# The last batch's store as two stores of 64 partitions on two queues, in a gated attention and feed-forward block

## The chip, the cores and the metric

One core of one Trainium2 chip runs the whole program in one launch. The metric is the device time of one execution in microseconds; before the change it is 62.48 us, the median of three runs (62.22 to 64.01).

The core's engines are PE (TensorE, matmuls), DVE (VectorE), ACT (ScalarE), POOL (GpSimd) and SP (SyncE, which here only issues DMAs). A DMA is issued by an engine's sequencer (SPq is SP's, ACTq is ScalarE's) and its packets are carried out by the core's 16 DMA engines.

## The reference

B = 8 batches of D = 128 rows and N = 256 columns, in float32. It is a gated cross attention with a sigmoid, followed by a gated feed-forward layer whose weights are rounded to three levels.

```python
x = x + jnp.tanh(g_xattn[0]) * xattn(_layernorm(x), ctx, ctx)
x = x + jnp.tanh(g_ffn[0]) * ffn(_layernorm(x), w1, b1, w2, b2)

def xattn(Q, K, V):                                  # (8, 128, 256) each
    s = jax.nn.sigmoid(jnp.einsum('bdn,bdm->bnm', Q, K) / sqrt(128))
    return jnp.einsum('bvn,bnm->bvm', V, s)

def ffn(x, w1, b1, w2, b2):                          # w1 (1024, 256), w2 (256, 1024)
    h = jnp.einsum('bsd,fd->bsf', x, _bit_quant(w1)) + b1
    return jnp.einsum('bsf,df->bsd', jax.nn.gelu(h), _bit_quant(w2)) + b2
```

## The kernel before, in words

The kernel is written by hand for each engine: each has its own list of instructions, in program order, and engines wait for each other on counting semaphores. A batch is one tile of 128 partitions by 256 columns (128 KB, rows of 1 KB).

SP first issues twelve loads: the activations in nine (`load`, line 171), the two halves of `w1` (lines 181, 182) and `w2` (line 184). ScalarE issues one small load at the start, 16 columns with the gates and the bias (line 298). Then the batches run through layer norm (DVE, POOL), scores and values (PE lines 544 and 557, with ACT's tanh at line 314), the residual `x1` (DVE line 415), the second layer norm, transposes (PE line 579), the up projection in sixteen units (`up`, PE line 592), the GELU and its remainder (ACT lines 341 and 344, DVE line 458) and the down projection (`down`, PE line 612, 16 matmuls for each batch).

The end of every batch is this: when `down(b)` has finished, DVE's `residual2(b)` (line 465) writes `out_sb[:, b, :]` and raises `out_done` by one; SP waits for `out_done` to reach b + 1 and issues the store of the batch (line 187), which raises `stored` by 16 when it has landed. There are eight such stores, in the order of the batches. The last three `down` follow one another on PE with nothing else in between, and `residual2(7)` is the last instruction of DVE. At the very end SP waits until `stored` is 128 (line 188); behind it stands only the barrier of all engines that ends the program (line 55 in the profile, a line of a helper).

ScalarE's list ends with `gelu(15)`, whose last instructions are those of lines 341 and 344; behind them stands only the barrier. The sequencers of all five engines take part in it.

Of the kernel before, what the change touches and what calls it, by code (L numbers as in the profile page):

```python
# [11 lines left out]
P = 128  # L12
# [3 lines left out]
def flamingo_gated_block(  # L16
# [6 lines left out]
    B, D, N = out.shape  # L23
# [31 lines left out]
    with ExitStack() as stack:  # L55
        def sb(name, shape, dt=F32):
            return stack.enter_context(nc.sbuf_tensor(name, shape, dt))

        def sem(name):
            return stack.enter_context(nc.semaphore(name))  # L60
# [16 lines left out]
        def cT_of(b):  # L77
            return a_sb[:, c_at[b] + N:c_at[b] + 2 * N]

        def b1_of(j):  # L80
            return a_sb[:, 2 + j:3 + j]
# [41 lines left out]
        out_sb = sb("out_sb", [P, B, N])  # L123
# [8 lines left out]
        def bank_of(name):  # L132
            return ring[at[name] % NB]
# [23 lines left out]
        b2g_done, x1b_done, o_done, out_done, stored = (  # L157
            sem("b2g_done"), sem("x1b_done"), sem("o_done"), sem("out_done"), sem("stored"))

        out_dram = out.rearrange("b d n -> d b n")  # L160

        def batch_wait(engine, b):

            engine.wait_ge(b_in[min(b - 2, 4)], 16)
# [3 lines left out]
        @block.sync  # L168
        def _(sp):
            def load(c0, c1, done):  # L170
                sp.dma_start(a_sb[:, c0:c1], acts[:, c0:c1]).then_inc(done, 16)  # L171

            load(HDR, HDR + N, x_in[0])
            load(HDR + N, HDR + 2 * N, x_in[1])
            load(HDR + 2 * N, HDR + 3 * N, c_in[0])
            load(HDR + 3 * N, HDR + 6 * N, c_in[1])
            load(HDR + 6 * N, HDR + 9 * N, b_in[0])
            load(HDR + 9 * N, HDR + 12 * N, b_in[1])
            load(HDR + 12 * N, HDR + 15 * N, b_in[2])
            load(HDR + 15 * N, HDR + 18 * N, b_in[3])  # L180
            sp.dma_start(w1_sb[:, 0:HALF], w1[:, 0:HALF]).then_inc(w1_in[0], 16)  # L181
            sp.dma_start(w1_sb[:, HALF:WCOLS], w1[:, HALF:WCOLS]).then_inc(w1_in[1], 16)  # L182
            load(HDR + 18 * N, HDR + 24 * N, b_in[4])
            sp.dma_start(w2_sb[:, :], w2).then_inc(w2_in, 16)
            for b in range(B):
                sp.wait_ge(out_done, b + 1)
                sp.dma_start(out_dram[:, b, :], out_sb[:, b, :]).then_inc(stored, 16)
            sp.wait_ge(stored, 16 * B)

        @block.gpsimd  # L190
        def _(pool):
# [104 lines left out]
        @block.scalar  # L296
        def _(act_e):
            act_e.dma_start(a_sb[:, 0:HDR], acts[:, 0:HDR]).then_inc(head_in, 16)
            nc.scalar.preload_act_table(ACT.Gelu)

            def scale_cT(b):
                if b < 2:
                    act_e.wait_ge(c_in[1], 16)
                else:
                    batch_wait(act_e, b)
                act_e.wait_ge(tgh_done, 1)
                nc.scalar.activation(cTs[:, b, :, :], cT_of(b).rearrange("p (c v) -> p c v", c=NC), ACT.Copy,
                                     scale=tgh[:, 0:1]).then_inc(cts_done, 1)

            def tanh(b):  # L310
                act_e.wait_ge(scores_done, b + 1)
                if b >= PR:
                    act_e.wait_ge(pv_done, b - PR + 1)
                nc.scalar.activation(probs[:, b % PR, :, 0:N], score_ps[b % 2][:, :].rearrange("p (c m) -> p c m", c=NC),  # L314
                                     ACT.Tanh, scale=0.5 * SM_SCALE).then_inc(tanh_done, 1)

            def abs_sum(i, h):
                if i == 0:
                    act_e.wait_ge(w1_in[h], 16)
                else:  # L320
                    act_e.wait_ge(w2_in, 16)
                if 2 * i + h > 0:
                    act_e.wait_ge(abs_done, 2 * i + h)
                w_flat = (w1_sb, w2_sb)[i]
                nc.scalar.activation(w_abs[:, :], w_flat[:, h * HALF:(h + 1) * HALF], ACT.Abs,  # L325
                                     accum_out=row_abs[:, i, h:h + 1]).then_inc(abs_done, 1)

            def z_hi(k):
                act_e.wait_ge(z_tr, k + 1)
                nc.scalar.activation(zT_hi[:, :, 2 * k * D:(2 * k + 2) * D],  # L330
                                     bank_of(f"T{k}")[:, :].rearrange("p (c t) -> p c t", c=NC),
                                     ACT.Copy).then_inc(zhi_done, 1)

            def gelu(u):

                a, e, slots = units[u]
                n = (e - a) * D
                act_e.wait_ge(h_done, u + 1)
                h = bank_of(f"U{u}")
                for i, j in enumerate(slots):  # L340
                    nc.scalar.activation(act_hi[:, u, i * n:(i + 1) * n], h[:, i * n:(i + 1) * n], ACT.Gelu,  # L341
                                         bias=b1_of(j), scale=-1.0)
                for i, j in enumerate(slots):
                    op = nc.scalar.activation(h[:, i * n:(i + 1) * n], h[:, i * n:(i + 1) * n], ACT.Gelu,  # L344
                                              bias=b1_of(j), scale=-1.0)
                op.then_inc(gelu_done, 1)

            def gates_tanh():
                act_e.wait_ge(head_in, 16)
                nc.scalar.activation(tg[:, :], gates, ACT.Tanh).then_inc(tg_done, 1)  # L350

            gates_tanh()
            scale_cT(0)
            tanh(0)
            scale_cT(1)
            tanh(1)
            scale_cT(2)
            scale_cT(3)
            tanh(2)
            scale_cT(4)  # L360
            scale_cT(5)
            abs_sum(0, 0)
            tanh(3)
            abs_sum(0, 1)
            tanh(4)
            abs_sum(1, 0)
            tanh(5)
            abs_sum(1, 1)
            z_hi(0)
            tanh(6)  # L370
            scale_cT(6)
            tanh(7)
            scale_cT(7)
            gelu(0)
            z_hi(1)
            gelu(1)
            gelu(2)
            gelu(3)
            gelu(4)
            gelu(5)  # L380
            gelu(6)
            z_hi(2)
            gelu(7)
            gelu(8)
            z_hi(3)
            gelu(9)
            gelu(10)
            gelu(11)
            gelu(12)
            gelu(13)  # L390
            gelu(14)
            gelu(15)

        @block.vector
        def _(dve):
# [309 lines left out]
```

## Time and profile before

| | us |
|---|---|
| median of 3 runs | 62.48 (62.22, 62.48, 64.01) |
| the profiled execution, device time | 62.04 |
| its span, first to last instruction | 60.1 |
| busy PE / PE weight loads | 52.7 / 45.9 |
| busy ACT / DVE / POOL | 39.3 / 37.2 / 36.0 |
| granted TensorE clock | 1.000 |
| last store: issued | 58.02 to 58.35 |

The profile is one execution; times in it count from its first instruction. The device time of that execution is 1.94 us more than its span, and 0.44 us less than the median of the three runs. Busy times overlap, since the engines run beside each other: the end is set by the chain of work that ended last. The view of windows gives the busy time of each engine in a stretch, the share of time in which the 16 DMA engines are busy, and what they move in GB/s. "To landing" is the time from the start of a DMA's issue to its completion.

### The profile page before, as it was taken

To read this page: it belongs to the slowest core of one execution; us is meant where nothing else is said; L and a number is where in the kernel's file an instruction comes from. 1 tells how busy PE (TensorE), PEld (TensorE's weight loads), DVE (VectorE), ACT (ScalarE), POOL (GpSimd) and SP (SyncE) were. 2 spreads that over 40 slices of the span, in tenths; PEclk is the share of its full clock that TensorE was granted. 3 is DMA by queue.
4 is the path that set the end of the run, shared out by engine and by line. 5 is a ranking of instruction groups with operands and counts; after the bars stand their busy time and mean duration, and the time that the engine had idled before them with its cause. 6 is when DMAs were issued, how large, how long until landed. Compare 5 with 4: busy or idle time off the path is not lost.

```text
span 60.1 us, 1089 instructions
## 1 busy us (share of the span) xinstructions
PE 52.7 (88%) x349; PEld 45.9 (76%) x349; DVE 37.2 (62%) x81; ACT 39.3 (65%) x94; POOL 36.0 (60%) x64
## 2 busy tenths in 40 slices
PE   2999986999980996899999899999999999999920
PEld 0434745776850885899999799999999999999910
DVE  1074357891999399697979995738476408840330
ACT  2610791889319969989999929499989999200000
POOL 6047068889789989999998998999900000000000
PEclk9999999999999999999999999999999999999999
DMA  0879999999920000000000000002003100222012
GB/s 0 192 174 372 366 394 321 360 443 433 429 98 0 0 0 5 5 0 11 0 0 5 0 0 0 0 0 87 11 0 125 49 0 0 87 87 87 33 55 87
DMA packets 3029, 6.49 MB, mean 108 GB/s; under 512 B 464, under 2 KB 1872, under 8 KB 2896
## 3 DMA queue, kind: packets, MB, share of 16 engines
q1 hardware_dynamic: 2880, 6.42, 29.9%
q8 instruction: 2, 0.03, 0.2%
q10 hardware_dynamic: 144, 0.01, 0.2%
q14 instruction: 3, 0.02, 0.1%
HBM read 5.38 MB, written 1.05 MB: 107 GB/s over the span
## 4 chain that ended last, share of the span: by engine, by line
PE 40%; POOL 22%; DMA 16%; SPq 8%; DVE 6%; issue 4%; POOLq 0%; DVEq 0%
PE bank L612 26%; DMA a_sb<-in_acts 16%; PE bank L592 13%; POOL large L250 12%; SPq L171 6%; POOL q_sb L215 5%; POOL z_sb L244 3%; DVE w2q L446 2%; PE bank L579 1%; DVE stats L403 1%; DVE out_sb L465 1%; SPq L181 1%; SPq L182 1%; DVE x L415 1%; DVE mv L405 1%
## 5 line engine op out<-in xcount | busy, mean ns | idle before, releaser
L592 PE MATMUL bank<-zT_hi,w1q 128*128 128x256 f32 x64 | 16.1, 292 | 0.0
L612 PE MATMUL bank<-w2q,act_hi 128*128 128x256 f32 x64 | 15.7, 285 | 0.2 <-DVE x L415 0.2
L612 PE MATMUL bank<-w2q,act_lo 128*128 128x256 f32 x64 | 15.5, 283 | 0.0
L592 PE MATMUL bank<-zT_lo,w1q 128*128 128x256 f32 x64 | 15.4, 280 | 0.0
L341 ACT ACTIVATE act_hi<-bank,a_sb 128x256 fp32r<-128x256 f32 x32 | 13.9, 508 | 1.4 <-PE bank L592 1.2
L344 ACT ACTIVATE bank<-bank,a_sb 128x256 f32<-128x256 f32 x32 | 13.7, 494 | 0.0
L458 DVE TENSOR_TENSOR act_lo<-bank,act_hi 128x512 fp32r<-128x512 f32 x16 | 10.8, 684 | 4.3 <-ACT bank L344 4.1
L612 PEld LDWEIGHTS bank<-w2q,act_hi 128*128 128x128 f32 x64 | 12.1, 189 | 0.4 <-issue 0.4
L612 PEld LDWEIGHTS bank<-w2q,act_lo 128*128 128x128 f32 x64 | 12.1, 190 | 0.0
L592 PEld LDWEIGHTS bank<-zT_hi,w1q 128*128 128x128 f32 x64 | 12.1, 188 | 0.1
L592 PEld LDWEIGHTS bank<-zT_lo,w1q 128*128 128x128 f32 x64 | 12.1, 188 | 0.1
L557 PE MATMUL bank<-probs,cTs 128*128 128x258 f32 x32 | 8.4, 391 | 1.7 <-ACT probs L314 1.7
L544 PE MATMUL bank<-a_sb,q_sb 128*128 128x256 f32 x32 | 8.7, 408 | 1.0 <-POOL q_sb L215 0.9
L544 PEld LDWEIGHTS bank<-a_sb,q_sb 128*128 128x128 f32 x32 | 6.0, 202 | 3.2 <-POOL q_sb L215 1.4
L557 PEld LDWEIGHTS bank<-probs,cTs 128*128 128x128 f32 x32 | 5.6, 190 | 3.2 <-ACT probs L314 2.6
L465 DVE SCALAR_TENSOR_TENSOR out_sb<-bank,ntg,x1b 128x256 f32<-128x256 f32 x8 | 3.8, 482 | 6.4 <-PE bank L612 5.9
L250 POOL TENSOR_SCALAR large<-w_sb,thr 128x1024 bf16<-128x1024 f32 x2 | 7.4, 3702 | 0.0
L403 DVE BATCH_NORM_STATS2 stats<-a_sb 128x6 f32<-128x256 f32 x8 | 3.4, 419 | 5.2 <-DMA a_sb<-in_acts 5.2
L314 ACT ACTIVATE probs<-bank 128x512 f32<-128x512 f32 x8 | 4.8, 594 | 2.7 <-PE bank L544 2.6
L256 POOL TENSOR_TENSOR x1b<-x,b2g 128x256 f32<-128x256 f32 x8 | 5.7, 748 | 0.0
L325 ACT ACTIVATE w_abs<-w_sb 128x1024 bf16<-128x1024 f32 x4 | 4.2, 1049 | 2.3 <-DMA w_sb<-in_w 2.3
L215 POOL TENSOR_SCALAR q_sb<-a_sb,neg_mean,rstd 128x256 f32<-128x256 f32 x6 | 5.4, 897 | 0.4
(42 smaller groups left out, 59.5 us busy)
## 6 DMA issues: line engine op xcount, KB each, us to landing
a_sb<-in_acts SPq DMA_DIRECT2D x5, 384.0 KB, 5.3
w_sb<-in_w SPq DMA_DIRECT2D x1, 1152.0 KB, 11.4
w_sb<-in_w SPq DMA_DIRECT2D x2, 512.0 KB, 7.6
out_x<-out_sb SPq DMA_DIRECT2D x8, 128.0 KB, 1.7
a_sb<-in_acts SPq DMA_DIRECT2D x1, 768.0 KB, 9.4
a_sb<-in_acts SPq DMA_DIRECT2D x3, 128.0 KB, 2.5
a_sb<-in_acts ACTq DMA_DIRECT2D x1, 8.0 KB, 2.7
```

The lines of the kernel that those rows point to most:

```text
L215: nc.gpsimd.tensor_scalar(q_sb[:, b, :], x_of(b), neg_mean1[:, b:b + 1], rstd1[:, b:b + 1], ALU.add, ALU.mult).then_inc(q_pool, 1)
L250: nc.gpsimd.tensor_scalar(large[:, 2 + h, :], w2_sb[:, h * HALF:(h + 1) * HALF], thr[:, 1:2], 1.0, ALU.is_gt, ALU.mult).then_inc(large_poo ...
L256: nc.gpsimd.tensor_tensor(x1b[:, b, :], x1[:, b, :], b2g[:, :], ALU.add).then_inc(x1b_done, 1)
L314: nc.scalar.activation(probs[:, b % PR, :, 0:N], score_ps[b % 2][:, :].rearrange("p (c m) -> p c m", c=NC), ACT.Tanh, scale=0.5 * SM_SCALE ...
L341: nc.scalar.activation(act_hi[:, u, i * n:(i + 1) * n], h[:, i * n:(i + 1) * n], ACT.Gelu, bias=b1_of(j), scale=-1.0)
L344: op = nc.scalar.activation(h[:, i * n:(i + 1) * n], h[:, i * n:(i + 1) * n], ACT.Gelu, bias=b1_of(j), scale=-1.0)
L458: nc.vector.tensor_tensor(act_lo[:, u, :], bank_of(f"U{u}")[:, :], act_hi[:, u, :].bitcast(F32), ALU.subtract).then_inc(lo_done, 1)
L465: nc.vector.scalar_tensor_tensor(out=out_sb[:, b, :], in0=o_ps[b % 2][:, 0:N], scalar=ntg[:, 0:1], in1=x1b[:, b, :], op0=ALU.mult, op1=ALU ...
L544: mm = nc.tensor.matmul(score_ps[b % 2][:, c * N:(c + 1) * N], q_sb[:, b, c * P:(c + 1) * P], c_of(b), start=True, stop=True)
L557: mm = nc.tensor.matmul(pv_ps[b % 2][:, 0:MW], cTs[:, b, c, :], probs[:, b % PR, c, :], start=(c == 0), stop=(c == NC - 1))
L592: mm = nc.tensor.matmul(bank_of(f"U{u}")[:, i * n:(i + 1) * n], w1q[:, j, c, :], part[:, c, a * D:e * D], start=(c == 0 and k == 0), stop= ...
L612: mm = nc.tensor.matmul(o_ps[b % 2][:, 0:N], part[:, first_unit[g] + u, col:col + D], w2q[:, j, :], start=(j == 0 and k == 0), stop=(j == ...
```

## The change

The first seven stores stay as they were. The eighth, that of batch 7, is written as two DMAs: partitions 0 to 63 from SP, partitions 64 to 127 from ScalarE. Each waits for `out_done` to reach 8, and each raises `stored` by 16, so the last wait of SP is for 144 in place of 128. ScalarE's DMA stands behind `gelu(15)`.

```diff
-            for b in range(B):
+            for b in range(B - 1):
                 sp.wait_ge(out_done, b + 1)
                 sp.dma_start(out_dram[:, b, :], out_sb[:, b, :]).then_inc(stored, 16)
-            sp.wait_ge(stored, 16 * B)
+
+            sp.wait_ge(out_done, B)
+            sp.dma_start(out_dram[0:P // 2, B - 1, :], out_sb[0:P // 2, B - 1, :]).then_inc(stored, 16)
+            sp.wait_ge(stored, 16 * (B + 1))
...
             gelu(15)
+            act_e.wait_ge(out_done, B)
+            act_e.dma_start(out_dram[P // 2:P, B - 1, :], out_sb[P // 2:P, B - 1, :]).then_inc(stored, 16)
```

The end of SP's list, as one piece of the difference (`out_x` is the output in memory, `in_acts` and `in_w` are inputs, line 55 is the closing barrier; line numbers behind the change are a few higher than before):

```order
 L171 DMA a_sb<-in_acts 128x1536
 L184 DMA w_sb<-in_w 128x2304
-L187 DMA out_x<-out_sb 128x256 [waits out_done] x8
+L187 DMA out_x<-out_sb 128x256 [waits out_done] x7
+L190 DMA out_x<-out_sb 64x256 [waits out_done]
 L55 UNCONDITIONAL_BRANCH [waits stored]
```

One of the eight full stores has become a store of 64 partitions at the same place; nothing else on SP's list moved.

The end of ScalarE's list before, from the last matmul unit but one (`act_hi` and `bank` are written by the GELU):

```order
L341 ACTIVATE act_hi<-bank,a_sb 128x256
L344 ACTIVATE bank<-bank,a_sb 128x256 x2
L341 ACTIVATE act_hi<-bank,a_sb 128x256 [waits h_done]
L341 ACTIVATE act_hi<-bank,a_sb 128x256
L344 ACTIVATE bank<-bank,a_sb 128x256 x2
L55 UNCONDITIONAL_BRANCH
```

and now (the same instructions, three lines further down):

```order
L347 ACTIVATE bank<-bank,a_sb 128x256 x2
L344 ACTIVATE act_hi<-bank,a_sb 128x256 [waits h_done]
L344 ACTIVATE act_hi<-bank,a_sb 128x256
L347 ACTIVATE bank<-bank,a_sb 128x256 x2
L397 DMA out_x<-out_sb 64x256 [waits out_done]
L55 UNCONDITIONAL_BRANCH
```

The one new row, with its wait, stands between the last GELU and the closing barrier. The lists of PE, DVE and POOL hold the same instructions in the same order as before.

## Rows read from the trace of the kernel before

**Rows 1.** The page: span, and the chain that ended last, by engine.

```profile
span 60.1 us, 1089 instructions
...
PE 40%; POOL 22%; DMA 16%; SPq 8%; DVE 6%; issue 4%; POOLq 0%; DVEq 0%
```

**Rows 2.** The chain in order of time, its end: start us, us, what.

```profile
47.87 9.61 PE bank L612 x80
...
57.50 0.48 DVE out_sb L465
```

**Rows 3.** SP's queue, what it waited for: us in total, times, longest.

```profile
SPq L187 <- DVE out_sb L465: 48.5, 7, 33.0
SPq L55 <- DMA out_x<-out_sb: 1.4, 1, 1.4
```

**Rows 4.** Timeline of the last 3 us: start us, us, engine, line, operation.

```profile
57.50 0.48 DVE L465 SCALAR_TENSOR_TENSOR out_sb<-bank,ntg,x1b 128x256 f32<-128x256 f32 x1 [1.44 <-PE bank L612]
58.02 0.33 SPq L187 DMA_DIRECT2D out_x<-out_sb  x1
```

**Rows 5.** Windows at the last store: stretch, us, engines, clock, DMA share, GB/s.

```profile
58.00:58.80 0.80, 0.00 (x0) 0.00 (x0) 0.00 (x0) 0.00 (x0) 0.00 (x0) 1.00 0.00 0
58.80:59.40 0.60, 0.00 (x0) 0.00 (x0) 0.00 (x0) 0.00 (x0) 0.00 (x0) 1.00 0.65 219
59.40:60.10 0.70, 0.00 (x0) 0.00 (x0) 0.00 (x0) 0.00 (x0) 0.00 (x0) 1.00 0.00 0
```

**Rows 6.** Line 55, the closing barrier: durations ns min/median/max, first and last start.

```profile
L55 SPq COMPARE_BRANCH  x1: 33/33/33, 59.7 to 59.7; - x1
L55 SPq EVENT_SEMAPHORE  x1: 17/17/17, 60.0 to 60.0; - x1
...
L55 PEldq EVENT_SEMAPHORE  x1: 51/51/51, 60.1 to 60.1; - x1
```

**Rows 7.** Timeline of ScalarE from 50 us on: its last instructions.

```profile
50.59 0.95 ACT L344 ACTIVATE bank<-bank,a_sb 128x256 f32<-128x256 f32 x2
```

**Rows 8.** Line 187, the eight stores: issue ns min/median/max, time to landing.

```profile
L187 SPq DMA_DIRECT2D out_x<-out_sb x8: 332/333/428, 39.9 to 58.0; - x8
...
DMA to landing us min/median/max: 1.7/1.7/1.8
```

**Rows 9.** Tile in_acts, stretch 0 to 1 us: the two queues' first loads.

```profile
L298 ACTq DMA_DIRECT2D a_sb<-in_acts x1: 396/396/396, 0.7 to 0.7; - x1
L171 SPq DMA_DIRECT2D a_sb<-in_acts x1: 382/382/382, 0.7 to 0.7; - x1
...
DMA to landing us min/median/max: 2.5/2.6/2.7
```

**Rows 10.** Timelines at the program's start: SP's queue and ScalarE's.

```profile
0.72 0.38 SPq L171 DMA_DIRECT2D a_sb<-in_acts  x1
...
0.72 0.40 ACTq L298 DMA_DIRECT2D a_sb<-in_acts  x1
```

**Rows 11.** Line 187, the stores of batches 1 and 2, back to back.

```profile
L187 SPq DMA_DIRECT2D out_x<-out_sb x2: 344/386/428, 45.1 to 45.5; - x2
...
DMA to landing us min/median/max: 1.7/1.8/1.8
```

**Rows 12.** Windows at these two stores, columns as in rows 5.

```profile
45.80:46.35 0.55, 0.55 (x7) 0.55 (x6) 0.55 (x1) 0.55 (x3) 0.00 (x0) 1.00 0.70 235
46.35:46.90 0.55, 0.55 (x7) 0.55 (x7) 0.07 (x1) 0.55 (x3) 0.00 (x0) 1.00 0.72 242
```

**Rows 13.** The page: DMA queues (q1 is SP's, q10 ScalarE's) and issues by size.

```profile
q1 hardware_dynamic: 2880, 6.42, 29.9%
...
q10 hardware_dynamic: 144, 0.01, 0.2%
...
a_sb<-in_acts SPq DMA_DIRECT2D x5, 384.0 KB, 5.3
...
a_sb<-in_acts SPq DMA_DIRECT2D x3, 128.0 KB, 2.5
a_sb<-in_acts ACTq DMA_DIRECT2D x1, 8.0 KB, 2.7
```

**Rows 14.** DMA view of 57.6 to 60.1 us: the last store's packets.

```profile
DMA packets 144, 0.13 MB, mean 52 GB/s; under 512 B 16, under 2 KB 144, under 8 KB 144
```

## The prediction

> **What bounds the kernel now.** I read the page first, for the span and for the chain that ended last, then the end of that chain in order of time, then what SP's queue waited for, and last the windows around the last store. The page puts the span at 60.1 us [rows 1]. From 47.87 us on the chain is 80 matmuls of the down projection, then the residual of batch 7 on DVE, 57.50 to 57.98 us [rows 2]. Behind it stands only the tail: 0.04 us to SP's wake-up, an issue of 0.33 us from 58.02 us on [rows 4], then 1.4 us in which SP waits for the store to land [rows 3], then the barrier, which begins with SP's branch at 59.7 us and ends with PE's semaphore at 60.1 us [rows 6].
>
> The reader is to see that 2.1 of the 60.1 us come after the last arithmetic, that the change touches these 2.1 us and nothing else, and what they are made of. The windows give it: from 58.0 to 58.8 us no DMA engine is busy; from 58.8 to 59.4 us they move the batch, at a busy share of 0.65, which is 0.39 us for each engine; from 59.4 us on they are idle again [rows 5]. So of the 1.7 us from issue to landing [rows 8], 0.8 us pass ahead of the first packet, about 0.55 us go to the data, and about 0.35 us lie between the last packet and SP's branch at 59.7 us. Only the middle piece is certain to have anything to do with the number of rows.
>
> **The change part by part.**
>
> SP's store of 64 partitions in place of 128. It starts at the same moment. Does its issue get shorter? The eight stores take 0.332 to 0.428 us to issue, with 0.333 us as the median [rows 8], and every DMA of this kernel has 128 partitions, so no row shows an issue with fewer. Bounds: if the issue goes with the rows it takes 0.17 us less; if it does not, nothing. The loads of 384 KB and of 128 KB have the same 128 rows, and the load of 8 KB on ScalarE's queue, with a 16th of the bytes, still took 0.40 us [rows 10, 13]: bytes do not set it, rows may. I take 0, since the piece that ends last will be the other half.
>
> ScalarE's store of 64 partitions. Its last activations end at 51.54 us [rows 7], 6.4 us before `out_done` reaches 8, so the new wait holds nobody: behind it on ScalarE stands only the barrier, which waits for SP anyway. That cover would have to shrink by 6.4 us before GELU delayed the store. The only issue on this queue in the trace took 0.396 us [rows 9] against 0.333 us for a store on SP: +0.06 us. It could also be as quick as SP's (0) or as slow as the slowest store (0.428 us, +0.10).
>
> The two issues side by side. The trace has this case once: at 0.72 us both queues issue at the same moment, and take 0.38 and 0.40 us [rows 10]. Had one waited for the other, its issue would have read about 0.7 us. So they overlap, and I add nothing. The bound on the other side is one whole issue, +0.33 us. The Trainium skill ("Perfetto Trace Analysis", DMA Instruction — HWDGE) says that the descriptor generator is locked for exclusive use, and that the reported time of an issue includes the wait for that lock. By that rule the second half would begin its descriptors when the first has made its own; the pair at 0.72 us does not bear it out for whole issues, though a lock held for a part of them could hide in these numbers.
>
> The data. Before, the last store is 144 packets: 128 rows and 16 small ones, one completion for each of the 16 DMA engines [rows 14]. That is 8 rows for each engine in 0.39 us of busy time [rows 5]. The change leaves 128 rows of 1 KB for the same 16 engines. If each half is spread over all 16, each engine gets 4 rows from either queue; if each half goes to 8 engines, each of these gets 8 rows. Either way the most loaded engine has 8 rows, 0.39 us. So the price is 0. At best the two queues would feed an engine at once and halve the 0.55 us, a gain of 0.27 us; but the engines are already at a busy share of 0.65 over the whole stretch, ramps included, so there is at most a third of it to win, 0.2 us. Bound: -0.2 us.
>
> The completions. There are now two DMAs and 32 completion packets in place of 16. All of queue 10's 144 packets before (9 for each engine) took 0.2% of 60.1 us, 0.12 us for each engine [rows 13], so one more small packet costs 0.01 us. The 0.35 us between the last packet and SP's branch stay, since the two halves' completions run beside each other: 0. SP's wait for 144 ends with the later half.
>
> The rest. The seven stores ahead, their issue and everything on PE, DVE and POOL are the same, and no other wait reads `stored`. The barrier starts from SP as before: 0.
>
> Sum: +0.06 (ScalarE's slower issue) + 0.01 (completion packets) = +0.07 us. Against the profiled execution: span 60.1 + 1.94 us around it = 62.04 us, and 62.11 us after. Its time lies 0.44 us under the median of the three runs, 62.48 us; the same +0.07 us on the median gives **62.55 us**.
>
> The Trainium skill ("DMA: Bandwidth & Descriptors", Rules for kernel authors) speaks against this very edit: of two transfers to disjoint partition halves it says "Don't bother — they serialize", since both halves spray across the same 16 engines. Read as a statement on the data, it makes the price of the data 0, as the rows do; read as one transfer after the other, it is the second rival below. No run so far shows which.
>
> **The rivals.**
>
> 1. *The halves really are quicker.* The issue goes with rows (-0.17 us) and the data overlap better (-0.2 us), on both queues. Together with +0.07 us this gives -0.3 us: 62.2 us. For it: 0.8 us pass ahead of the first packet [rows 5], and nothing shows that they are fixed. Against it: 8 KB took no less time to land (2.7 us) than 128 KB did (2.5 us) [rows 13]. That is 0.5%, far from 2%.
>
> 2. *One half goes after the other.* The nearest rows are the stores of batches 1 and 2, which SP issued 0.4 us apart [rows 11]. Their data come in two blocks of 0.55 us, one behind the other [rows 12], and the second landed (45.5 + 1.8) - (45.1 + 1.7) = 0.5 us after the first. For two halves on two queues this gives +0.33 us (one issue) to +0.5 us: 62.8 to 63.0 us. Against it are the overlapping issues at 0.72 us [rows 10].
>
> 3. *ScalarE's queue is slow* — the one that ends on the other side. Its only DMA took 2.7 us to land with 8 KB [rows 9]. Against the 2.5 us of SP's first loads that is +0.2 us; against the 1.7 us of a store it would be +1.0 us if it were a property of the queue and not of loads at the start: 62.7 to 63.5 us. SP's wait goes to the later half, so all of it would show. To be slower by 2% it has to reach 1.25 us, so it would need a little more still than the worst reading of the row, for instance a first use after 57 us of rest. Against it: SP's loads beside it are slow too, so the 2.7 us belongs to the load.
>
> **How the numbers follow.** A measurement of this kernel can tell some 2% from no change, which is 1.25 us here; everything above is smaller. Chances: the forecast (within -0.1 to +0.2 us) 0.70; rival 1, 0.12; rival 2, 0.12; rival 3, 0.06, of which 0.02 beyond 1.25 us. The range takes in rivals 1 and 2, each with the bounds of its row, and the scatter between executions (62.04 to 62.48 us of three of the four that I have; the fourth is 64.01 us): 62.05 to 63.2 us. Slower by over 2%: 0.02 from rival 3 and 0.01 for a scatter such as the 64.01 us, together 0.03. Faster by over 2% would need to take 1.25 us off a tail of 2.1 us of which at most 0.37 us is in question: 0.01. The rest, 0.96, is no change.
>
> **What would show it.** In the profile after: an issue on ScalarE's queue at about 58.02 us, within 0.02 us of SP's; if it begins or ends 0.3 us later, rival 2. Issue of 0.33 us on SP and 0.33 to 0.43 us on ScalarE; about 0.17 us on either would speak for rival 1. In the windows the DMA engines are busy from 58.8 to 59.4 us in one block; two blocks, or an end past 59.6 us, would be rival 2. Both halves land 1.6 to 1.8 us after issue; 2.0 us or more on ScalarE's would be rival 3. Queue 10 goes from 144 to 224 packets and queue 1 from 2880 to 2816, since 64 rows and 16 completions move to the one and 64 rows leave the other. SP's wait ahead of the barrier stays 1.4 us, give or take 0.1 us. The prediction fails if the tail from the residual's end to the span's end, 2.1 us, moves by more than 0.2 us, or if anything ahead of 57.5 us moves with the change.

## The result and the profile after

The changed kernel takes 62.86 us, the median of 20 runs (62.38 to 64.34), against 62.30 us for the kernel before in 20 runs beside it (61.99 to 64.01). The ratio of the fast executions (a few of either kernel run longer, at a lower granted clock, and are left out) is 1.0074, 95% interval 1.005 to 1.0098: about 0.46 us slower, well under 2%, and clear of the scatter. The forecast was 62.55 us, or +0.07 us.

First, the profiled execution of the changed kernel is 61.6 us long, 1.5 us more than before, and two thirds of that are not the change. The chain in order of time shows where (start us, us, what):

```profile
5.70 10.54 DMA a_sb<-in_acts
...
58.50 0.48 DVE out_sb L470
```

The residual of batch 7 begins 1.0 us later than in [rows 2], and the loads at the start, which the change does not touch, landed in 10.54 us; in the profile before, the page's issue table has 9.4 us for this load. A second profile of the same kernel, taken later, shows that this is scatter between executions (same view):

```profile
5.80 9.32 DMA a_sb<-in_acts
...
57.55 0.48 DVE out_sb L470
```

So only what follows the residual counts: from its end to the end of the span. Before, that was 60.1 - 57.98 = 2.12 us. After, it is 61.6 - 58.98 = 2.62 us in the first profile and 60.7 - 58.03 = 2.67 us in the second: 0.50 and 0.55 us more. I call this stretch the tail. Five other kernels below that end with one whole store (the whole store on ScalarE, and the probes of pairs, of single stores, of loads and of six more heights) have tails of 2.13 to 2.17 us, so 0.5 us is far outside its scatter.

What the tail now holds, first as the timeline of the changed kernel (start us, us, engine, line, operation); it answers to [rows 4]:

```profile
58.50 0.48 DVE L470 SCALAR_TENSOR_TENSOR out_sb<-bank,ntg,x1b 128x256 f32<-128x256 f32 x1 [1.44 <-PE bank L617]
59.02 0.53 SPq L190 DMA_DIRECT2D out_x<-out_sb  x1
59.02 0.55 ACTq L397 DMA_DIRECT2D out_x<-out_sb  x1
```

Both halves start at the same moment, 0.04 us behind the residual, as the change says. But an issue that took 0.33 us for 128 partitions takes 0.53 and 0.55 us for 64. The page's queues and issues by size (packets, MB, share of 16 engines; KB each, us to landing) answer to [rows 13] and [rows 8]:

```profile
q1 hardware_dynamic: 2816, 6.36, 29.5%
q10 hardware_dynamic: 224, 0.07, 0.6%
...
out_x<-out_sb SPq DMA_DIRECT2D x7, 128.0 KB, 1.7
...
out_x<-out_sb SPq DMA_DIRECT2D x1, 64.0 KB, 2.0
out_x<-out_sb ACTq DMA_DIRECT2D x1, 64.0 KB, 2.2
```

Half of the bytes land later than the whole did: 2.0 and 2.2 us after issue (2.0 and 2.3 us in the second profile), against 1.7 us. Last, the windows of the second profile from the issue on (stretch, us, engines, clock, DMA share, GB/s), which answer to [rows 5]:

```profile
58.10:58.90 0.80, 0.00 (x0) 0.00 (x0) 0.00 (x0) 0.00 (x0) 0.00 (x0) 1.00 0.00 0
58.90:59.20 0.30, 0.00 (x0) 0.00 (x0) 0.00 (x0) 0.00 (x0) 0.00 (x0) 1.00 0.00 0
59.20:60.00 0.80, 0.00 (x0) 0.00 (x0) 0.00 (x0) 0.00 (x0) 0.00 (x0) 1.00 0.70 164
60.00:60.70 0.70, 0.00 (x0) 0.00 (x0) 0.00 (x0) 0.00 (x0) 0.00 (x0) 1.00 0.00 0
```

The reader is to see two changes. The silence ahead of the first packet is 1.1 us long in place of 0.8 us, and the same 128 KB then take 0.8 us in place of 0.6 us, at 164 in place of 219 GB/s. What follows the data is 0.7 us as before. 0.3 and 0.2 us are the 0.5 us of the tail.

### The profile page after: what moved, and what is told of

It is laid out like the page before. It is cut to its first block, busy times and chain, and to the rows that moved or that the text cites. A ratio compares the mean times of both kernels' runs of the same rounds, so it can differ in the third digit from the quotient of the medians.

```text
span 61.6 us, 1090 instructions
## 1 busy us (share of the span) xinstructions
PE 52.7 (85%) x349; PEld 45.9 (74%) x349; DVE 37.3 (60%) x81; ACT 39.3 (64%) x94; POOL 35.7 (58%) x64
## 3 DMA queue, kind: packets, MB, share of 16 engines
q1 hardware_dynamic: 2816, 6.36, 29.5%
## 4 chain that ended last, share of the span: by engine, by line
PE 39%; POOL 22%; DMA 17%; SPq 7%; DVE 5%; issue 4%; POOLq 0%; DVEq 0%
PE bank L617 25%; DMA a_sb<-in_acts 17%; PE bank L597 12%; POOL large L253 12%; SPq L171 6%; POOL q_sb L218 5%; POOL z_sb L247 3%; DVE w2q L451 2%; PE bank L584 1%; DVE stats L408 1%; SPq L182 1%; DVE out_sb L470 1%; SPq L181 1%; DVE x L420 1%; DVE mv L410 1%
## 5 line engine op out<-in xcount | busy, mean ns | idle before, releaser
L310 ACT ACTIVATE cTs<-a_sb,tgh 128x256 f32<-128x256 f32 x8 | 3.9, 502 | 2.8 <-DMA a_sb<-in_acts 2.8
```

## The experiments

Two theories stood against each other from the start, and a third beside them. **A**: two DMAs issued at the same moment share something and stretch each other. **B**: a DMA of 64 partitions is slower to issue than one of 128, wherever it stands. **C**: ScalarE's queue is slow. The stores of batches 0 to 6 are waited for by nothing but the end, so most questions could be put there, several in one kernel, with batch 7 stored whole by SP as before. Edits with "wait" and "store" in them are written in short.

### Pairs: rows, columns, and both halves on one queue

```diff
+ sp: wait out_done 5; store [0:64, 4, :]          act: wait out_done 5; store [64:128, 4, :]
+ sp: wait out_done 6; store [:, 5, 0:128]         act: wait out_done 6; store [:, 5, 128:256]
+ sp: wait out_done 7; store [0:64, 6, :]; store [64:128, 6, :]
```

> The store of batch 7 is whole and on SP again. Three earlier stores, which nothing waits for, are cut in two: batch 4 by rows (64 partitions on SP, 64 on ScalarE, at the same moment, as in the changed kernel), batch 5 by columns (128 partitions by 128 columns on each queue, same moment), batch 6 by rows with both halves on SP, one after the other. Theory A (two issues at the same moment share one generator of descriptors and stretch each other): batch 4 and batch 5 both show issues of 0.5 us or more on both queues and landings of 2.0 to 2.2 us; batch 6 shows issues of at most 0.43 us and a first landing of 1.7 us. Theory B (a DMA of 64 partitions is issued more slowly than one of 128): batch 4 and batch 6 show 0.5 us each, batch 5 shows 0.33 us. Theory C (ScalarE's queue is slow): only ScalarE's issues are long, SP's stay at 0.33 us. The tail after 57.5 us is 2.1 us by every theory, as before the change.

The stores of this kernel, by line (issue ns min/median/max, first and last start us); lines 189 and 404 are the rows of batch 4, 191 and 406 the columns of batch 5, 193 and 194 the two halves on SP, 197 the whole batch 7:

```profile
L189 SPq DMA_DIRECT2D out_x<-out_sb x1: 525/525/525, 52.6 to 52.6; - x1
L404 ACTq DMA_DIRECT2D out_x<-out_sb x1: 549/549/549, 52.6 to 52.6; - x1
L191 SPq DMA_DIRECT2D out_x<-out_sb x1: 338/338/338, 54.5 to 54.5; - x1
L406 ACTq DMA_DIRECT2D out_x<-out_sb x1: 374/374/374, 54.5 to 54.5; - x1
L193 SPq DMA_DIRECT2D out_x<-out_sb x1: 472/472/472, 56.5 to 56.5; - x1
L194 SPq DMA_DIRECT2D out_x<-out_sb x1: 597/597/597, 57.0 to 57.0; - x1
L197 SPq DMA_DIRECT2D out_x<-out_sb x1: 337/337/337, 58.4 to 58.4; - x1
```

The pair by rows repeats the changed kernel to within 0.003 us on either queue. The pair by columns is issued at the same moment too and takes 0.34 and 0.37 us; and the two halves on one queue, with nobody beside them, take 0.47 and 0.60 us. So the long issue belongs to the 64 partitions and not to the company (B). Landings were 2.0 and 2.2 us by rows, 1.6 and 1.8 us by columns, 1.9 and 2.1 us for the two halves on one queue. The queue's share of these last two, in the window from 56.4 to 59.0 us, reads (packets, MB, share of 16 engines):

```profile
q1 hardware_dynamic: 160, 0.13, 22.3%
```

That is 0.58 us for each engine, against 0.39 us for as many rows in one store ([rows 5]).

### Each alone

```diff
+ act: wait out_done 5; store [:, 4, :]            (whole, nobody beside it)
+ sp: wait out_done 6; store [0:64, 5, :]          act: wait; 1 us activation; store [64:128, 5, :]
+ sp: wait out_done 7; store [0:112, 6, :]         act: wait out_done 7; store [112:128, 6, :]
```

> The store of batch 7 is whole and on SP again. Batch 4 is stored whole by ScalarE alone; batch 5 by rows, SP's half at once and ScalarE's half 1.2 to 1.4 us later, behind an activation of 1 us that computes nothing of use, so that each half is issued alone; batch 6 as 112 partitions on SP and 16 on ScalarE at the same moment. Theory A: all three lone issues take 0.33 to 0.43 us and land in 1.6 to 1.8 us, those of ScalarE too; in batch 6 both issues are stretched, SP's to 0.4 us or more, and the less the smaller the partner is if the price goes with the rows. Theory B: the lone halves take 0.5 us. Theory C: ScalarE's whole store takes 0.5 us or lands in over 2 us.

```profile
L401 ACTq DMA_DIRECT2D out_x<-out_sb x1: 357/357/357, 52.7 to 52.7; - x1
L189 SPq DMA_DIRECT2D out_x<-out_sb x1: 526/526/526, 54.6 to 54.6; - x1
L406 ACTq DMA_DIRECT2D out_x<-out_sb x1: 527/527/527, 55.7 to 55.7; - x1
L191 SPq DMA_DIRECT2D out_x<-out_sb x1: 352/352/352, 56.6 to 56.6; - x1
L408 ACTq DMA_DIRECT2D out_x<-out_sb x1: 382/382/382, 56.6 to 56.6; - x1
```

Columns as above. 64 partitions take 0.526 us on SP and 0.527 us on ScalarE with no other issue running, and land in 2.0 us on either. ScalarE's whole store takes 0.357 us and lands in 1.7 us, which is what SP does, so C falls. The last pair brought what I had not looked for: ScalarE's 16 partitions, 16 KB, landed in 2.0 us beside SP's 112, which landed in 1.7 us. That points to something of A, though not in the issue; but no run has 16 partitions alone, so this pair does not tell company from height.

### Loads, whole stores, and a small delay

```diff
+ sp: wait out_done 5; load 128x256                act: wait out_done 5; load 128x16
+ sp: wait out_done 6; store [:, 4, :]             act: wait out_done 6; store [:, 5, :]
+ sp: wait out_done 7; store [0:64, 6, :]          act: wait; 0.2 us activation; store [64:128, 6, :]
```

> The store of batch 7 is whole and on SP again. When batch 4 is ready, two loads that nothing uses start at the same moment, the same two shapes as at the program's start (128 by 256 on SP, 128 by 16 on ScalarE). When batch 5 is ready, batch 4 is stored whole by SP and batch 5 whole by ScalarE at the same moment. Batch 6 is stored by rows, ScalarE's half behind a small activation of about 0.2 us. Theory A in the form in which only stores collide: the loads take 0.38 to 0.40 us, as at the start; in the form in which the start was a special case, both are 0.5 us or more. The whole stores at the same moment: 0.5 us or more on both, landing 2.2 us or more. The pair with the 0.2 us delay: both issues stretched less than in the changed kernel. Theory B expects the whole stores at 0.33 us and the halves at 0.5 us whatever the delay. Theory C expects only ScalarE's to be long.

```profile
L192 SPq DMA_DIRECT2D out_x<-out_sb x1: 333/333/333, 54.3 to 54.3; - x1
L406 ACTq DMA_DIRECT2D out_x<-out_sb x1: 374/374/374, 54.3 to 54.3; - x1
L194 SPq DMA_DIRECT2D out_x<-out_sb x1: 526/526/526, 56.2 to 56.2; - x1
L411 ACTq DMA_DIRECT2D out_x<-out_sb x1: 530/530/530, 56.4 to 56.4; - x1
```

Two whole stores at the same moment: 0.333 and 0.374 us, no stretch on SP and 0.02 us on ScalarE (0.357 us alone). They landed in 1.9 and 2.1 us, where one alone takes 1.7 us. The loads took 0.340 and 0.373 us and landed in 2.0 and 2.3 us. With ScalarE's half 0.24 us behind SP's, both landed in 2.0 us, where at the same moment ScalarE's takes 2.2 us: the pair ends at 0.24 + 2.0 = 2.24 us either way. So a second DMA at the same moment is held up by about 0.2 us behind its issue, and waiting these 0.2 us first costs nothing more.

### The whole store on ScalarE's queue

```diff
-            for b in range(B):                     (SP)
+            for b in range(B - 1):
+            act_e.wait_ge(out_done, B)
+            act_e.dma_start(out_dram[:, B - 1, :], out_sb[:, B - 1, :]).then_inc(stored, 16)
```

> The store of batch 7 is whole, and issued by ScalarE alone. Theory A: within 0.1 us of the kernel before (ratio 0.998 to 1.003), issue 0.33 to 0.40 us, landing 1.7 us. Theory B: the same. Theory C: slower by 0.3 to 0.5 us (ratio 1.005 to 1.008), since this is the queue that is slow.

The ratio is 0.9997, 0.9954 to 1.004; issue 0.354 us, landing 1.7 us. The tail is 60.1 - 57.96 = 2.14 us. The queue is not the cause, measured on the path that sets the end.

### Other heights

```diff
+ sp: wait out_done 5; store [0:32, 4, :]          act: wait; 1 us activation; store [32:128, 4, :]
+ sp: wait out_done 6; store [0:48, 5, :]          act: wait; 1 us activation; store [48:128, 5, :]
+ sp: wait out_done 7; store [32:96, 6, :]         act: wait; 1 us activation; store [0:32, 6, :]
+ sp: after batch 7: store [96:128, 6, :]
```

> Stores of other heights, each issued alone, in places that nothing waits for: batch 4 as 32 partitions on SP and, 1.2 us later, 96 on ScalarE; batch 5 as 48 on SP and 80 on ScalarE; batch 6 as partitions 32 to 95 on SP and 0 to 31 on ScalarE; the store of batch 7 is whole, and partitions 96 to 127 of batch 6 follow it. What is known by now: alone, 64 partitions took 0.526 us to issue, 128 took 0.333 us, 112 took 0.352 us and 16 took 0.382 us. Theory B1 (64 is an odd case, or the power of two below 128): 32 also long, 48, 80 and 96 at 0.35 to 0.40 us. Theory B2 (the issue is short only when the partitions go to the engines in some even way, 8, 7 or 1 for each engine, and long between): 32, 48, 80 and 96 (2, 3, 5 and 6 for each engine) all near 0.5 us. Theory B3 (it is where the rows lie): partitions 32 to 95 differ from the 0.526 us of partitions 0 to 63. Landings follow the issue: 1.7 us with a short one, 2.0 us with a long one.

```profile
L189 SPq DMA_DIRECT2D out_x<-out_sb x1: 345/345/345, 52.4 to 52.4; - x1
L406 ACTq DMA_DIRECT2D out_x<-out_sb x1: 352/352/352, 53.5 to 53.5; - x1
L191 SPq DMA_DIRECT2D out_x<-out_sb x1: 324/324/324, 54.3 to 54.3; - x1
L410 ACTq DMA_DIRECT2D out_x<-out_sb x1: 323/323/323, 55.4 to 55.4; - x1
L193 SPq DMA_DIRECT2D out_x<-out_sb x1: 599/599/599, 56.2 to 56.2; - x1
```

32, 96, 48 and 80 partitions are all quick (0.32 to 0.35 us, landings 1.5, 1.8, 1.6 and 1.7 us); 64 is long, also when it begins at partition 32. B2 falls. So does B3 as the reason why 64 is slow; the 0.599 us are more than the 0.526 us of partitions 0 to 63, but the upper half, partitions 64 to 127, took 0.527 us in one run and 0.597 us in another, so no rule of place comes out of it. Of B1, the power of two falls with 32.

### The change by columns

```diff
+            sp.dma_start(out_dram[:, B - 1, 0:128], out_sb[:, B - 1, 0:128]).then_inc(stored, 16)
+            act_e.dma_start(out_dram[:, B - 1, 128:256], out_sb[:, B - 1, 128:256]).then_inc(stored, 16)
```

> The change with columns in place of rows: batch 7 is stored as 128 partitions by 128 columns from SP and the same from ScalarE, at the same moment. If two queues at once were what costs (theory A), slower than before by 0.4 us, as the changed kernel is (ratio 1.006 to 1.008). If the 64 partitions are what costs (theory B), issues of 0.34 and 0.37 us and landings of 1.6 and 1.8 us, as in the pair by columns inside the earlier probe, so the tail is 0.1 us longer than before: ratio 1.000 to 1.003.

The ratio is 1.0037, 1.0003 to 1.007: slower than before by 0.02 to 0.4 us, where 1.000 to 1.003 was expected. Issues 0.333 and 0.366 us, landings 1.6 and 1.8 us, tail 60.2 - 58.01 = 2.19 us, 0.07 us more than before. The direction and the issues are as B says; the middle of the interval is above what the one profile shows, and the interval reaches into the 1.006 to 1.008 of A, so it is the profile and not the ratio that speaks against A here.

### One half only, and the changed kernel again

```diff
+            sp.dma_start(out_dram[0:64, B - 1, :], out_sb[0:64, B - 1, :]).then_inc(stored, 16)
```

> Only partitions 0 to 63 of batch 7 are stored, by SP alone; ScalarE stores nothing, and partitions 64 to 127 of batch 7 are left out of the output. Half of the bytes, one queue, one completion. Theory A: faster than before or equal (ratio 0.996 to 1.000). Theory B: slower than before although it moves less, by 0.3 us (landing 2.0 against 1.7 us): ratio 1.003 to 1.006. The difference to the changed kernel is what the second queue beside it costs: 0.15 to 0.2 us.

> The changed kernel once more, on the same chip as the two beside it. By all theories: ratio 1.005 to 1.010, issues of 0.52 and 0.55 us at the same moment, landings of 2.0 and 2.2 us, a tail from the residual's end to the span's end of 2.6 us against 2.1 us before.

The second profile of the changed kernel was read above; its ratio is 1.0112, 1.0071 to 1.0153. The half alone, by line and in windows:

```profile
L189 SPq DMA_DIRECT2D out_x<-out_sb x1: 539/539/539, 58.3 to 58.3; - x1
```

```profile
58.20:59.30 1.10, 0.00 (x0) 0.00 (x0) 0.03 (x1) 0.00 (x0) 0.00 (x0) 1.00 0.00 0
59.30:59.40 0.10, 0.00 (x0) 0.00 (x0) 0.00 (x0) 0.00 (x0) 0.00 (x0) 1.00 0.00 0
59.40:60.00 0.60, 0.00 (x0) 0.00 (x0) 0.00 (x0) 0.00 (x0) 0.00 (x0) 1.00 0.48 109
```

With half of the bytes, one queue and one completion for each engine, the first packet still comes 1.1 us after the issue began, and the tail is 60.6 - 58.22 = 2.38 us, 0.26 us longer than with the whole store. Against this, the changed kernel's 2.67 us are 0.29 us more. That is the price of the other 64 rows, which the half alone does not move, together with that of their queue; the two are not told apart by this run. The queues' shares tell how much of it is data; first the half alone (window 58.2 to 60.6 us), then the changed kernel (second profile, 57.8 to 60.7 us):

```profile
q1 hardware_dynamic: 80, 0.07, 12.1%
...
q1 hardware_dynamic: 80, 0.07, 10.2%
q10 hardware_dynamic: 80, 0.07, 9.2%
```

The half alone keeps each engine busy for 0.29 us, the two halves on two queues for 0.56 us, and the two halves on one queue, in the first probe, for 0.58 us. So the pair has the busy time of two such halves, on one queue or on two. The ratio of the half alone is 1.0018, 0.9976 to 1.0061, which takes in 1, and does not prove that it is slower. The split into 0.26 and 0.29 us rests on profiles, not on medians.

### Another cut: 80 and 48, 96 and 32 partitions

```diff
+            sp.dma_start(out_dram[0:80, B - 1, :], ...)      act_e: out_dram[80:128, B - 1, :]
...
+            sp.dma_start(out_dram[0:96, B - 1, :], ...)      act_e: out_dram[96:128, B - 1, :]
```

> The change with another cut: batch 7 as 80 partitions on SP and 48 on ScalarE at the same moment, all else as in the changed kernel. If 64 partitions are what costs: issues of 0.32 to 0.37 us, landings of 1.7 and 1.7 to 1.9 us, a tail of 2.1 to 2.3 us and a ratio of 1.000 to 1.003. If two queues at once, or a second completion, were what costs: ratio 1.006 to 1.011 as in the changed kernel.

> The same with 96 partitions on SP and 32 on ScalarE. Alone, 32 partitions landed in 1.5 us and 96 in 1.8 us. Same numbers by both theories as for 80 and 48; if the later, smaller half is what sets the end, this cut is the best of all and may equal the kernel before (ratio 0.998 to 1.002).

The first kernel's stores by line, and its windows from the issue on:

```profile
L189 SPq DMA_DIRECT2D out_x<-out_sb x1: 348/348/348, 58.7 to 58.7; - x1
L396 ACTq DMA_DIRECT2D out_x<-out_sb x1: 380/380/380, 58.7 to 58.7; - x1
```

```profile
58.70:59.50 0.80, 0.00 (x0) 0.00 (x0) 0.00 (x0) 0.00 (x0) 0.00 (x0) 1.00 0.00 0
59.50:59.60 0.10, 0.00 (x0) 0.00 (x0) 0.00 (x0) 0.00 (x0) 0.00 (x0) 1.00 0.31 92
...
60.00:60.20 0.20, 0.00 (x0) 0.00 (x0) 0.00 (x0) 0.00 (x0) 0.00 (x0) 1.00 0.60 190
60.20:60.30 0.10, 0.00 (x0) 0.00 (x0) 0.00 (x0) 0.00 (x0) 0.00 (x0) 1.00 0.05 10
```

The silence is back to 0.8 us, with no piece of 64 partitions; the data still take 0.7 us, and ScalarE's 48 partitions land 2.0 us after issue where 48 alone (on SP) took 1.6 us. The tail is 61.1 - 58.66 = 2.44 us, 0.3 us over before. The ratio is 1.0058 (1.0026 to 1.0091), so my expectation of 1.000 to 1.003 failed: I had put nearly the whole loss on the 64 partitions, and a cut by rows costs something without them too. A second queue alone does not explain it, since the cut by columns has two queues as well and a tail only 0.07 us longer. Part of the price lies in the cutting itself: alone, 80 and 48 partitions keep each engine busy for 0.28 and 0.18 us, 0.46 us together, where the whole store takes 0.39 us; side by side they take 0.50 us. Why the tail grows more by rows than by columns stays open: no run has two pieces of other heights on one queue. 96 and 32 give issues of 0.342 and 0.380 us, landings of 1.8 and 2.0 us, a tail of 61.0 - 58.59 = 2.41 us and a ratio of 1.0025 (0.9987 to 1.0063), which does not part it from the kernel before, nor from the cut at 80. No cut beat the kernel before.

### What it is about 64

```diff
+ sp: wait out_done 5; store [0:64, 4, 0:128]      act: wait; 1 us activation; store [0:64, 4, 128:256]
+ sp: wait out_done 6; store [0:64, 5, :] as (64, 2, 128)   act: wait; 1 us; load 64x256
+ sp: wait out_done 7; store [0:72, 6, :]          act: wait; 1 us activation; store [72:128, 6, :]
```

> What else makes a DMA slow to issue, each issued alone where nothing waits for it: batch 4, partitions 0 to 63, as 64 by 128 on SP and 64 by 128 on ScalarE 1.2 us later; batch 5, partitions 0 to 63, with its row written as two pieces of 128 columns in both patterns, on SP; a load of 64 by 256 that nothing uses, on ScalarE; batch 6 as 72 partitions on SP and 56 on ScalarE. The remaining halves of batches 4 and 5 follow the whole store of batch 7. If it is the number 64 of partitions, whatever is in the row and whichever way the data go: 0.52 to 0.60 us for both of batch 4, for batch 5 and for the load, 0.32 to 0.36 us for 72 and 56. If it is stores of 64 KB in rows of 1 KB: the two of batch 4 and perhaps the load are at 0.33 us. If it is how the pattern is written: batch 5 is at 0.33 us.

```profile
L190 SPq DMA_DIRECT2D out_x<-out_sb x1: 526/526/526, 52.3 to 52.3; - x1
L408 ACTq DMA_DIRECT2D out_x<-out_sb x1: 547/547/547, 53.4 to 53.4; - x1
L192 SPq DMA_DIRECT2D out_x<-out_sb x1: 466/466/466, 54.3 to 54.3; - x1
L194 SPq DMA_DIRECT2D out_x<-out_sb x1: 391/391/391, 56.2 to 56.2; - x1
L416 ACTq DMA_DIRECT2D out_x<-out_sb x1: 606/606/606, 57.3 to 57.3; - x1
```

64 partitions are long with rows of 512 B too (lines 190, 408), a little less with the row written as two pieces (0.466 us), and for a load (0.505 us). The two pieces were not two transfers, though: that store left 80 packets, 64 rows and 16 completions, like one written plainly. 72 took 0.391 us, but 56 took 0.606 us, the longest of all. The window of that store has 70 packets on its queue, 56 rows and 14 completions, so 14 DMA engines with 4 rows each; 64 is 16 engines with 4 rows each. That suggested the next and last try:

```diff
+ sp: store [0:40, 4, :]     act, 1 us later: store [40:128, 4, :]
+ sp: store [0:44, 5, :]     act, 1 us later: store [44:128, 5, :]
+ sp: store [0:104, 6, :]    act, 1 us later: store [104:128, 6, :]
```

> Six more heights, each issued alone where nothing waits for it: batch 4 as 40 partitions on SP and 88 on ScalarE, batch 5 as 44 and 84, batch 6 as 104 and 24; batch 7 whole. In the probe before, 56 partitions left 70 packets, which is 56 rows and 14 completions, so 14 DMA engines with 4 rows each, and took 0.606 us to issue; 64 partitions are 16 engines with 4 rows each and took 0.526 us. If it is 4 rows for each engine that makes an issue slow: 40 (10 engines by 4) and 44 (11 by 4) are slow, 0.5 to 0.6 us, and 88 (11 by 8), 84 (14 by 6), 104 (13 by 8) and 24 (12 by 2) are quick, 0.32 to 0.39 us. If it is the heights from 56 to 64 as such: all six are quick. If it is heights that do not divide 128 in a simple way, or fewer than 16 engines, all six are slow, and 64 stays apart.

```profile
L189 SPq DMA_DIRECT2D out_x<-out_sb x1: 367/367/367, 52.3 to 52.3; - x1
L405 ACTq DMA_DIRECT2D out_x<-out_sb x1: 572/572/572, 53.4 to 53.4; - x1
L191 SPq DMA_DIRECT2D out_x<-out_sb x1: 309/309/309, 54.2 to 54.2; - x1
L409 ACTq DMA_DIRECT2D out_x<-out_sb x1: 332/332/332, 55.3 to 55.3; - x1
```

In order: 40, 88, 44 and 84 partitions. 44 partitions left 55 packets, 11 engines with 4 rows each, and were the quick ones at 0.309 us; 88 were slow at 0.572 us; 104 and 24 took 0.312 and 0.308 us. So none of the three ideas holds. What is shown: a DMA of 64 partitions took 0.466 to 0.599 us to issue in all 20 cases in the profiles of the changed kernel and the experiments, on both queues, as store and as load, from partition 0, 32 or 64; of the other heights tried (16, 24, 32, 40, 44, 48, 72, 80, 84, 96, 104, 112) every one took 0.31 to 0.43 us, and 56 and 88, each tried once, took 0.57 to 0.61 us. Which property of the height decides it stays open.

## Why the prediction was right, and where its steps failed

The time lay in the range, the sign and the 0.96 for no change held, and nothing ahead of the residual moved. The sum was wrong in size: +0.07 us forecast, +0.46 us measured, outside the -0.1 to +0.2 us that had 0.70. The range held the result because it took in the price of rival 2, whose mechanism did not happen: that is luck. So is the sign, since the +0.06 us that gave it was not the cause. The condition that I had set myself, a tail that moves by no more than 0.2 us, was not met: it moved by 0.5 us.

- **SP's store of 64 partitions in place of 128** was taken at 0, bounded by -0.17 us and nothing. This step failed first. I reasoned that fewer rows could only make the issue shorter or leave it alone, and so had no bound on the side on which it fell: 0.526 us alone against 0.333 us, +0.19 us, and 0.3 us later for the first packet and for the landing. SP's wait ahead of the barrier, forecast to stay at 1.4 us, became 1.7 us on top of the longer issue.
- **ScalarE's issue**, +0.06 us from the one load of 0.396 us: alone, a whole store on that queue took 0.354 to 0.357 us, +0.02 us. The term was small and is now known; the half took 0.55 us for the reason above. Its wait held nobody, as said.
- **The two issues side by side**, 0: right for the issues (0.333 and 0.374 us for two whole stores). The bound of +0.33 us, one behind the other, did not come about. The rule of the Trainium skill ("Perfetto Trace Analysis", DMA Instruction — HWDGE), an exclusive lock whose wait is counted in the issue, would have given one of them about 0.7 us if the lock were held for a whole issue; no pair in these runs shows it. A lock held for a short part of an issue could still hide in the 0.02 to 0.03 us by which ScalarE's issue is longer than alone.
- **The data**, 0: the second failed step. That 8 rows for each engine cost the same 0.39 us of busy time however they are cut does not hold: two DMAs of 4 rows for each engine took 0.56 us, and each alone takes 0.29 us. The stretch of data went from 0.6 to 0.8 us, with the 80 and 48 to 0.7 us. ScalarE's part landed 0.2 to 0.5 us later with a partner than a DMA of the same height alone: 2.2 for 2.0 us with 64 partitions, 2.1 for 1.7 us with 128, 2.0 for 1.6 us with 48, 2.0 for 1.5 us with 32.
- **The completions and the barrier**: as forecast. Queue 1 went from 2880 to 2816 packets and queue 10 from 144 to 224, and the 0.7 us behind the data are unchanged.
- **Rival 2** had the price, +0.33 to +0.5 us, but not the mechanism: the halves were issued together, and their data were one block. **Rival 3** fell with the whole store on ScalarE. **Rival 1** fell with the half alone, which was not quicker than the whole. The signs that I had set for the rivals misled: a landing of 2.0 us or more on ScalarE was to mean rival 3, and data past 59.6 us rival 2. Both were seen (2.2 us, and data until after 59.9 us in the second profile), and neither rival's mechanism was at work: ScalarE's queue is as quick as SP's with a whole store, and no issue waited for the other.
- The rule of the Trainium skill against splitting ("DMA: Bandwidth & Descriptors", Rules for kernel authors: "Don't bother — they serialize") agrees with these runs in its advice: by rows, by columns and at two other cuts, no pair ended sooner than the one store did. Its reason is that both halves use the same engines, with their packets interleaved when two engines issue them; the one block of data in the windows agrees. As to "serialize", the runs show less than that word: ScalarE's half landed 0.2 to 0.3 us behind SP's.

## What to carry to other kernels

A store of 128 KB that ends a kernel is silence, data and receipt, 0.8, 0.55 and 0.35 us here; cutting it in two pieces that start together shortened none of these, lengthened the data, and with pieces of 64 partitions the silence too. Before a DMA is cut, time a DMA of the new shape alone, in a place that nothing waits for: the duration of an issue in the trace is that of its shape and need not fall with its size. Where an edit's cost is bounded by rows of other shapes, leave a bound on the bad side too.

## What the runs showed of the hardware that I had not expected

- A DMA of 64 partitions is slower to issue than one of 128 (0.53 against 0.33 us alone) and lands later (1.9 to 2.0 against 1.7 us) with half of the bytes. 56 and 88 are slow to issue too, in one case each (their landings are not in the profiles), while 32, 48, 80, 96 and eight other heights are not.
- A half alone keeps each DMA engine busy for 0.29 us, and a whole store for 0.39 us: half of the rows took three quarters of the time. 80 partitions alone took 0.28 us.
- Two DMAs issued at the same moment from SP and ScalarE do not lengthen each other's issue by more than 0.02 to 0.03 us, but ScalarE's landed 0.2 to 0.5 us later than a DMA of its height alone (32, 48, 64 and 128 partitions).
- Issued 0.24 us behind SP's, ScalarE's half lost nothing (2.0 us): the two ended at the same 2.24 us as when they started together.
- The height of a transfer shows in its number of packets: 56 partitions left 70 packets and 44 left 55, which is 14 and 11 beyond the rows. Read as one completion for each engine, as the 16 of [rows 14] are, such a DMA runs on fewer than the 16 engines.
